# A ninth main slot, other places for the last passed channels, and a reordered ScalarE step in a binary convolution kernel

### Which function is being tuned?

```
P = 128
x_act, x_idle = x[:, :P], x[:, P:]
out = hardtanh(bn1(bconv3x3(x_act, w1)) + x_act)         # bconv: signs of input and of weight
x_idle = x_idle + move0_bias
out = channel_shuffle(concat([out, x_idle]))
x_act2, x_idle2 = out[:, :P], out[:, P:]
out = hardtanh(bn2(bconv3x3(x_act2, w2)) + x_act2)
x_idle2 = x_idle2 + move1_bias
out = channel_shuffle(concat([out, x_idle2]))
```

### What was edited?

- There are nine main slots for eight, and four pass slots for six. The passed channels of the last six images go in pairs into the two halves of the main slots of images 23, 24 and 25, once those have been stored.
- At the start SyncE issues the loads of images 0 to 8 at once, the last of them behind the signs of both weights, where it issued those of images 0 to 4 and the others one a step. The load of the parameters stands behind the first half of image 0.
- The mixed channels of images 0 to 2 are loaded from ScalarE's queue, behind the copy to the high tile.
- Within a step SyncE issues the load of image c + 3 ahead of the passed loads; before, it came behind them. The tables of the passed loads and additions are moved by up to one step in places.
- In a step ScalarE makes the final bias ahead of the passed addition, and the passed addition comes behind the store of the finished image; in the first four and the last steps it stays where it was.

```diff
@@ -33,12 +33,15 @@
 CHUNK = CHUNK_ROWS * SIDE
 BANK = 512
 HPIX = HROWS * SIDE
-MAIN_SLOTS = 8
+MAIN_SLOTS = 9
 HIGH_SLOTS = 2
-PASS_SLOTS = 6
+PASS_SLOTS = 4
 AHEAD = 3
-AHEAD_AT_START = 5
+
+MIXES_AT_START = 3
 PASS_AT_START = 4
+
+LATE = 6
 WARM_UP = 24
 WARM_GAP = 8
 FILL = 12
@@ -105,17 +108,23 @@
 
 
 def high_slot(it, c):
-    return c % HIGH_SLOTS, it * (MAIN_SLOTS // HIGH_SLOTS) + c // HIGH_SLOTS
-
-
-
-
-PASS_LOADS = {1: (4, 5), 2: (6,), 3: (7, 8), 4: (9,), 5: (10,), 7: (11,), 8: (12,), 10: (13,), 11: (14,),
-    13: (15,), 15: (16,), 16: (17,), 18: (18,), 19: (19,), 21: (20,), 23: (21,), 24: (22,), 26: (23,),
-    27: (24,), 28: (25,), 29: (26, 27), 30: (28, 29), 31: (30, 31)}
-PASS_ADDS = {1: (0, 1), 2: (2, 3), 3: (4, 5, 6), 4: (7,), 5: (8,), 6: (9,), 7: (10,), 9: (11,), 10: (12,),
-    12: (13,), 13: (14,), 15: (15,), 17: (16,), 18: (17,), 20: (18,), 21: (19,), 23: (20,), 25: (21,),
-    26: (22,), 28: (23,), 29: (24,), 30: (25,), 31: (26, 27), 32: (28, 29), 33: (30, 31)}
+    return c % HIGH_SLOTS, c // HIGH_SLOTS
+
+
+def late_slot(n):
+
+    late = n - (IMAGES - LATE)
+    return None if late < 0 else (IMAGES - MAIN_SLOTS + late // 2, late % 2)
+
+
+
+
+PASS_LOADS = {2: (4, 5), 3: (6, 7), 4: (8,), 5: (9,), 6: (10,), 7: (11,), 9: (12,), 10: (13,), 12: (14,),
+    13: (15,), 15: (16,), 16: (17,), 18: (18,), 19: (19,), 21: (20,), 22: (21,), 24: (22,), 25: (23,),
+    27: (24,), 28: (25, 26, 27), 29: (28, 29), 30: (30, 31)}
+PASS_ADDS = {1: (0, 1), 2: (2, 3), 3: (4, 5), 4: (6,), 5: (7,), 6: (8,), 7: (9,), 8: (10,), 9: (11,),
+    11: (12,), 12: (13,), 14: (14,), 15: (15,), 17: (16,), 18: (17,), 20: (18,), 21: (19,), 23: (20,),
+    24: (21,), 26: (22,), 27: (23,), 29: (24,), 30: (25,), 31: (26, 27), 32: (28, 29), 33: (30, 31)}
 
 
 def binary_block(nc, x, w1, w2, params, out):
@@ -180,6 +189,8 @@
         high_out = [sem(f"high_out{s}") for s in range(HIGH_SLOTS)]
         pass_in = [sem(f"pass_in{s}") for s in range(PASS_SLOTS)]
         pass_out = [sem(f"pass_out{s}") for s in range(PASS_SLOTS)]
+        late_in = {n: sem(f"late_in{n}") for n in range(IMAGES - LATE, IMAGES)}
+        late_out = {n: sem(f"late_out{n}") for n in range(IMAGES - LATE, IMAGES)}
         s_lanes0 = sem("s_lanes0")
         s_lanes = sem("s_lanes")
         upper_ready = [sem(f"upper_ready{k}") for k in (1, 2)]
@@ -202,18 +213,27 @@
         def rows(tile, first, count, pitch=SIDE):
             return tile[:, first * pitch:(first + count) * pitch]
 
+        def pass_place(n):
+
+            if late_slot(n):
+                home, half = late_slot(n)
+                return rows(main[home % MAIN_SLOTS], half * HROWS, HROWS), late_in[n], late_out[n], 0
+            slot, turn = n % PASS_SLOTS, n // PASS_SLOTS
+            return pass_tile[slot][:, :], pass_in[slot], pass_out[slot], turn
+
         def bank_view(k):
             return conv[k][:, :].rearrange("p (c n) -> p c n", n=BANK)[:, :, 0:CHUNK]
 
         def chunk_view(ap):
             return ap.rearrange("p (c n) -> p c n", n=CHUNK)
 
+        def mixed_channels(n):
+            return x[n:n + 1, P:P + HALF, :].rearrange("o i q -> (o i) q")
+
         block = ctx.enter_context(nc.Block())
 
         @block.sync
         def _(sp):
-            sp.dma_start(par[:, :], params).then_inc(s_par, 16)
-
             def load_act(it, c, reused=True):
                 slot, turn = main_slot(it, c)
                 if reused:
@@ -223,55 +243,61 @@
                 sp.dma_start(main[slot][:, :], src).then_inc(act_in[slot], 16)
 
             def load_pass(n):
-                slot, turn = n % PASS_SLOTS, n // PASS_SLOTS
-                if turn:
-
-                    sp.wait_ge(pass_out[slot], turn * 16)
+                tile, loaded, stored, turn = pass_place(n)
+                if late_slot(n):
+
+                    home = late_slot(n)[0]
+                    sp.wait_ge(main_out[home % MAIN_SLOTS], home // MAIN_SLOTS * 16 + 16)
+                elif turn:
+
+                    sp.wait_ge(stored, turn * 16)
                 src = x[n:n + 1, P + HALF:2 * P, :].rearrange("o i (h q) -> (o i h) q", h=2)
-                sp.dma_start(pass_tile[slot][:, :], src).then_inc(pass_in[slot], 16)
+                sp.dma_start(tile, src).then_inc(loaded, 16)
 
             def load_mix(it, c):
-                slot, turn = main_slot(it, c)
-
-                sp.wait_ge(moved, image(it, c) + 1)
-                src = x[bass.ds(image(it, c), 1), P:P + HALF, :].rearrange("o i q -> (o i) q")
-                sp.dma_start(main[slot][1::2, :], src).then_inc(mix_in[slot], 16)
+                n, slot = image(it, c), main_slot(it, c)[0]
+
+                sp.wait_ge(moved, n + 1)
+                sp.dma_start(main[slot][1::2, :], mixed_channels(n)).then_inc(mix_in[slot], 16)
 
 
             first = x[0:1, 0:P, :].rearrange("o (a i) q -> (o i) a q", a=2)
             split = (HROWS + 1) * SIDE
             sp.dma_start(main[0][:, 0:split], first[:, :, 0:split]).then_inc(s_first, 16)
+            sp.dma_start(par[:, :], params).then_inc(s_par, 16)
             sp.dma_start(raw_w[0], w1).then_inc(s_w[0], 16)
             sp.dma_start(main[0][:, split:PIX], first[:, :, split:PIX]).then_inc(act_in[0], 16)
             load_act(0, 1, reused=False)
             sp.dma_start(raw_w[1], w2).then_inc(s_w[1], 16)
-            for c in range(2, AHEAD_AT_START):
+            for c in range(2, MAIN_SLOTS):
+                if c == MAIN_SLOTS - 1:
+
+                    sp.wait_ge(s_signs[0], 1)
+                    sp.wait_ge(s_signs[1], 1)
                 load_act(0, c, reused=False)
-                load_pass(c - 2)
-            load_pass(PASS_AT_START - 1)
+                if c - 2 < PASS_AT_START:
+                    load_pass(c - 2)
 
             it = 0
             for c in range(IMAGES + 1):
                 leaving = image(it, c - 1)
-                if leaving is not None:
+                if leaving is not None and leaving >= MIXES_AT_START:
                     load_mix(it, c - 1)
+                ahead = c + AHEAD
+                if image(it, ahead) is not None and ahead >= MAIN_SLOTS:
+                    load_act(it, ahead)
                 for n in PASS_LOADS.get(c, ()):
                     load_pass(n)
-                ahead = c + AHEAD_AT_START - 1 if c < MAIN_SLOTS - AHEAD else c + AHEAD
-                if image(it, ahead) is not None and c > 0 and not (c < MAIN_SLOTS - AHEAD and ahead >= MAIN_SLOTS):
-                    if ahead == MAIN_SLOTS - 1:
-
-                        sp.wait_ge(s_signs[0], 1)
-                        sp.wait_ge(s_signs[1], 1)
-                    load_act(it, ahead, reused=ahead >= MAIN_SLOTS)
 
             for s in range(HIGH_SLOTS):
                 sp.wait_ge(high_out[s], 16 * (IMAGES // HIGH_SLOTS))
             for s in range(PASS_SLOTS):
-                sp.wait_ge(pass_out[s], 16 * len(range(s, IMAGES, PASS_SLOTS)))
+                sp.wait_ge(pass_out[s], 16 * len(range(s, IMAGES - LATE, PASS_SLOTS)))
+            for n in late_out:
+                sp.wait_ge(late_out[n], 16)
             for s in range(MAIN_SLOTS):
 
-                sp.wait_ge(main_out[s], 16 * (IMAGES // MAIN_SLOTS + in_halves(IMAGES - MAIN_SLOTS + s)))
+                sp.wait_ge(main_out[s], 16 * sum(1 + in_halves(n) for n in range(s, IMAGES, MAIN_SLOTS)))
 
         @block.vector
         def _(dve):
@@ -546,6 +572,12 @@
                 dst = out[bass.ds(n, 1), :, :, pixels].rearrange("o i (a z) q -> (o i a) z q", z=2)[:, 0, :]
                 act_engine.dma_start(dst, main[slot][:, pixels]).then_inc(main_out[slot], 16)
 
+            def add_passes(c):
+                for n in PASS_ADDS.get(c, ()):
+                    tile, loaded, _, turn = pass_place(n)
+                    act_engine.wait_ge(loaded, turn * 16 + 16)
+                    nc.scalar.activation(tile, tile, ACT.Identity, bias=pass_add).then_inc(pass_added, 1)
+
 
             act_engine.wait_ge(s_chain, 1)
             act_engine.wait_ge(s_first, 16)
@@ -567,6 +599,10 @@
                     act_engine.wait_ge(clipped[0], leaving + 1)
                     nc.scalar.activation(high_tile[slot][:, :], main[main_slot(it, c - 1)[0]][:, :], ACT.Identity,
                                          bias=high_add).then_inc(moved, 1)
+                    if leaving < MIXES_AT_START:
+
+                        act_engine.wait_ge(moved, leaving + 1)
+                        act_engine.dma_start(main[leaving][1::2, :], mixed_channels(leaving)).then_inc(mix_in[leaving], 16)
                 if c > 0 and image(it, c + 1) is not None:
                     lower_signs_of(c + 1)
                 if is_last(leaving):
@@ -574,11 +610,8 @@
                     round_low(1, last, reused=True)
                 if now is not None:
                     round_low(0, now, reused=not isinstance(now, int) or now > 0)
-                for n in PASS_ADDS.get(c, ()):
-                    slot, turn = n % PASS_SLOTS, n // PASS_SLOTS
```

(18 more changed lines are left out.)

### What did one profiled run look like?

How to read it: one execution, slowest core, us unless ns; L and a number is a source line. 1 busy time by engine, 2 the same in 40 slices (tenths; PEclk the granted TensorE clock), 3 DMA queues, 4 the chain that set the end, 5 groups by cost and what they waited for, 6 DMA issues and landing times. The chain is left out here.

```text
span 500.1 us, 6751 instructions
## 1 busy us (share of the span) xinstructions
PE 460.5 (92%) x2628; PEld 254.5 (51%) x2628; DVE 450.2 (90%) x361; ACT 422.1 (84%) x227; POOL 134.6 (27%) x131
## 2 busy tenths in 40 slices
PE   5979799999999999999999999999999999999570
PEld 2445355555555555555555555555555555555330
DVE  4758789999989999999999999999999999899474
ACT  2488969999798989979889989989899989888954
POOL 1011042333322322233332322233332233134220
PEclk9999899999999999999999999999999999999977
DMA  7999999999999999999999999999999999999997
GB/s 304 424 422 424 427 424 428 414 389 408 431 429 420 407 405 409 418 429 378 433 425 399 424 429 389 431 424 425 420 407 427 426 411 427 425 425 425 428 427 323
DMA packets 24428, 206.84 MB, mean 414 GB/s; under 512 B 3296, under 2 KB 3296, under 8 KB 12512
## 3 DMA queue, kind: packets, MB, share of 16 engines
q1 hardware_dynamic: 12352, 103.95, 50.9%
q0 software_dynamic: 7168, 51.38, 24.5%
q10 hardware_dynamic: 4896, 51.38, 24.3%
HBM read 103.95 MB, written 102.76 MB: 413 GB/s over the span
## 5 line engine op out<-in xcount | busy, mean ns | idle before, releaser
L454 PE MATMUL conv<-packed,signs 128*128 128x392 f16 x2304 | 413.1, 335 | 21.6 <-DVE packed L316 11.4
L454 PEld LDWEIGHTS conv<-packed,signs 128*128 128x128 f16 x2304 | 222.5, 98 | 201.5 <-issue 37.3
L633 POOL TENSOR_SCALAR main<-main,t 128x1568 f32<-128x1568 f32 x58 | 94.9, 1636 | 285.0 <-DVE packed L316 279.3
L331 DVE SCALAR_TENSOR_TENSOR main<-conv,t,main 128x1568 f32<-128x1568 f32 x64 | 118.2, 1848 | 5.7 <-PE conv L464 5.2
L323 DVE SCALAR_TENSOR_TENSOR main<-low_conv,t,main 128x1568 f32<-128x1568 f16 x64 | 117.9, 1843 | 4.0 <-ACT low_conv L526 4.0
L526 ACT ACTIVATE low_conv<-conv 128x1568 f16<-128x1568 f32 x64 | 94.1, 1470 | 28.0 <-PE conv L454 27.8
L568 ACT ACTIVATE high<-main,t 128x3136 f32<-128x3136 f32 x32 | 93.1, 2908 | 15.3 <-DVE main L338 15.3
L590 ACT ACTIVATE main<-main,t 128x3136 f32<-128x3136 f32 x30 | 87.0, 2900 | 2.9 <-DVE main L338 2.2
L316 DVE TENSOR_TENSOR packed<-upper,lower 128x1680 f16<-128x1680 f16 x64 | 66.2, 1034 | 7.6 <-issue 0.9
L338 DVE TENSOR_SCALAR main<-main,t 128x3136 f32<-128x3136 f32 (+1 forms) x37 | 67.6, 1828 | 1.4
L534 ACT ACTIVATE upper<-main,t 128x1624 f16<-128x1624 f32 x31 | 50.9, 1641 | 19.3 <-DMA main<-x 18.9
(11 more groups left out here) (43 smaller groups left out, 20.5 us busy)
## 6 DMA issues: line engine op xcount, KB each, us to landing
main<-x SPq DMA_DIRECT2D x31, 1568.0 KB, 13.2
out<-main ACTq DMA_DIRECT2D x30, 1568.0 KB, 12.6
pass<-x SPq DMA_DIRECT2D x32, 784.0 KB, 13.1
main<-x SPq DMA_DIRECT2D x32, 784.0 KB, 10.1
out<-high POOLq DMA_DIRECT2D x32, 784.0 KB, 8.6
out<-pass POOLq DMA_DIRECT2D x32, 784.0 KB, 11.6
out<-main ACTq DMA_DIRECT2D x4, 784.0 KB, 5.2
main<-w SPq DMA_DIRECT2D x2, 576.0 KB, 8.5
```

What stands on the lines that cost most here:

```text
L331: nc.vector.scalar_tensor_tensor(out=x_up, in0=bank_view(buffers(k, n)[0]), scalar=gain[:, k:k + 1], in1=x_up, op0=ALU.mult, op1=ALU.add). ...
L454: ins = nc.tensor.matmul(conv[b][:, chunk * BANK:chunk * BANK + CHUNK], signs[k][:, tap * P:(tap + 1) * P], window[:, :, 0:SIDE], start=(t ...
L633: return nc.gpsimd.tensor_scalar(part, part, high[:, 1:2], low[:, 1:2], ALU.min, ALU.max)
```

### How long did it take before?

| | us |
|---|---|
| median of 3 executions | 503.52 |
| their range | 502.97 to 506.66 |
| the profiled execution, time | 501.85 |
| the profiled execution, span | 500.1 |
| TensorE busy in the span | 460.5 (92%) |
| VectorE busy | 450.2 (90%) |
| ScalarE busy | 422.1 (84%) |
| GpSimd busy | 134.6 (27%) |
| moved by DMA: 206.84 MB, mean rate | 414 GB/s |

### Faster or slower?

The edit cost 2.5% of the run time.

The change makes the kernel slower: 516.68 us in the median (515.89 to 516.98), against 504.38 us for the kernel before beside it. The ratio is 1.0249, with a 95% interval of 1.0208 to 1.029. The profiled execution took 515.89 us and its span is 514.1 us, 14.0 us more than before.

The account below looks back on a forecast made before the run. The prediction took the DMA to bound the kernel. From 503.5 us it took 1.3 us for idle DMA at the end and 0.7 us for a steadier rate, giving 501.5 us, range 498.0 to 505.0.

Parts of the forecast that it names:

- The kernel is bound by its DMA: Whole kernel: the 16 DMA engines are busy nearly throughout, and the change leaves the same 206.84 MB to move.
- removes much of that wait: SyncE's queue: a ninth slot cuts much of the 157.8 us wait for stores of main slots, off the path.
- only where it fills DMA time that was idle: Whole kernel: saved waits count only in idle DMA time, 5.2 us over the first and last 10 us.
- the sum: Whole kernel: 503.5 us less 1.3 and 0.7 us gives 501.5 us.
- TensorE gets going earlier: Start: loads from ScalarE's queue no longer stand behind others, so the middle finishes sooner; no size of its own.
- shorten this: End: passed loads a step earlier shorten VectorE's 4.50 us wait for the last mixed load; the final chain starts sooner.
- The 1.3 us: End: of 2.7 us of idle DMA, 1 to 1.5 us was expected back; 1.3 us entered the forecast.
- The way to a slower end that was named: End: four pass slots and late loads block SyncE's queue, some 5 us, about 508 us; over 1% slower given 0.06.
- The rate of the middle: Over 400 us: steadier queues mend a tenth of the gap from 418 to 426 GB/s, 0.8 us; 0.7 us entered.

Follow-up runs that it names:

- the run with 8.3 us: The changed kernel with the mixed loads of images 28 to 31 issued from ScalarE's queue, behind the copy to the high tile: 508.37 us, ratio 1.0082.

### Why was the prediction wrong?

**The main cause of the outcome.** The changed kernel is 2.5% slower because SyncE asks for loads in bulk in two places, and a small load that an engine needs next then stands behind them in the same in-order queue. At the start the active loads of images 0 to 8 go out at once; a passed load behind them took 24.6 us to land, ScalarE stood 9.29 us in front of it, and TensorE lost 7.78 us. Near the end three passed loads go out in one step; the mixed load of image 28 behind them took 18.6 us to land and VectorE waited 7.90 us. Each time the late copy to the high tile then held back SyncE's next loads, and the DMA ran with too little to do. With images 5 to 8 loaded one a step the kernel took 511.21 us, with the passed loads of the end one step later 507.99 us, and with both 503.12 us, 0.9999 times the kernel before (0.9968 to 1.003): the two account for all of the loss.

**"The kernel is bound by its DMA": right before the change.** The DMA share is at 1.0 but for the first and last 10 us, and no byte was added.

**The ninth slot "removes much of that wait", and the wait is off the path: right.** The active loads' wait for stores of main slots, 157.8 us in the kernel before, is gone from the trace of the changed kernel. With the two losses undone the ninth slot is still there, and the time is level.

**Savings in waits count "only where it fills DMA time that was idle": the step that failed.** The step was read one way only: the sum had two small gains and nothing for a wait that the new orders add. A busy DMA stays busy only while loads and stores keep being released, and in this kernel the release hangs on compute: each mixed load waits for a ScalarE copy, and each store for the engine that finishes its tile. TensorE was busy for 98.0 to 99.5% of the time from 200 to 400 us in the kernel before, so a stall in compute can't be caught up quickly: the changed kernel was 7.2 us behind at the copy of image 4 and still 5.2 us behind at those of images 16 and 29. A stall of 8 us therefore opens idle time in the DMA: from 70 to 110 us the rate fell from 422 to 330 GB/s, from 440 to 490 us from 426 to 344 GB/s, worth some 8.7 and 9.6 us.

**"TensorE gets going earlier" at the start: right up to 61 us, then lost.** With the mixed loads of images 0 to 2 in a queue of their own, VectorE's wait of 2.87 us for one of them went, and a run of matmuls that began at 64.30 us in the kernel before began at 61.41 us. But the passed loads did not get such a queue, and ScalarE waits for those in program order. The next stall of TensorE, 7.78 us, took more than was won, and the copy of image 3 came 6.2 us later than before. The prediction didn't ask what stood behind the nine active loads. Those of images 6 to 8 took 40 to 47 us to land.

**Passed loads a step earlier "shorten this", the wait of 4.50 us for the last mixed load: right for that wait, wrong for the time.** VectorE's wait for the last mixed load did fall, to 2.02 us:

```profile
486.18 1.06 DVE L317 TENSOR_SCALAR upper<-main,t 128x1624 f16<-128x1624 f32 x1 [2.02 <-DMA main<-x]
```

The prediction saw the passed loads leave the place ahead of the last mixed load, and not that they enter the place ahead of the mixed load of image 28, for which VectorE then waited 7.90 us. With the last passed loads put back by one step, the wait for the last mixed load was 4.74 us again, and the kernel was 8.7 us faster for it. Moved in this way alone in the kernel before, they cost 0.87% (0.55 to 1.18%). The 1.3 us that the sum took off for idle DMA at the end did not come: the share of the last 10 us is 0.74, where it was 0.73.

**The way to a slower end that was named, late loads blocking SyncE's queue on stores of images 23 to 25 for about 508 us: the right queue, the wrong blocker.** SyncE's passed loads waited 7.9 us in all for stores of main slots, 3.8 us at the longest. With the late slots kept, the loss at the end went when the last passed loads came one step later (507.99 us) and also when only the last four mixed loads had another queue (508.37 us). With no late slot, but the passed loads in one clump, there was a loss: 507.68 us against 503.96 us.

**The rate of the middle: right in kind.** From 110 to 440 us it rose from 417 to 422 GB/s, some 3.9 us. The sum allowed 0.7 us. It is a gain that the two holes swallow, and with both losses undone the kernel is still only level at 503.12 us, so the runs don't show it as a gain of the whole.

**What stays open.** With images 5 to 8 loaded one a step ScalarE still waited 4.38 us for a passed load. Whether the four pass slots, which make load 4 wait for a store until about 44 us, are to blame for that rest wasn't tried on its own. They can't be the whole of the 9.29 us: ScalarE asked for load 4 at 60.0 us, and the active loads issued ahead of it in the same queue landed only by 64.8 us. It is open too why the clump of passed loads costs 8.7 us in the changed kernel (516.68 against 507.99 us) and only 3.7 us in the kernel before.

### What carries over to other kernels?

Where the DMA is saturated and loads go out in order, "earlier" for one load is "later" for each one that is issued behind it: for every load that is moved, look up the next load in the same queue that an in-order engine waits for, and what that engine's stall releases late. Keep a load that is needed within a step out of the queue that fills ahead, or spread the filling over steps. Loads that are finished early don't by themselves leave the DMA idle at the end: with the passed loads just as early and the last four mixed loads in another queue, it kept 415 GB/s from 440 to 490 us.

### What was not expected of the hardware?

The time from issue to landing of the same 784 KB load goes with what stands ahead of it in its queue: 8.3 us, 9.9 us and 18.6 us for the mixed load of image 28 with the DMA share at 1.0 around it each time. With one queue full of loads the other one was served as fast as ever: in the run with 8.3 us all seven mixed loads issued from ScalarE's queue took 8.2 to 9.6 us.

TensorE's clock adds to a stall. TensorE ran no matmul from 68.75 to 76.53 us. The granted clock was still 1.00 from 69 to 72 us and fell within the stall: 0.50 from 75 to 78 us and 0.53 from 78 to 81 us, the lower of its two levels, 1.2 GHz of 2.4, for nearly all of that time. The first four matmuls on TensorE's return took 1.49 us, where 0.83 us is usual:

```profile
75.00:78.00 3.00, 1.48 (x5) 0.73 (x6) 0.00 (x0) 3.00 (x3) 1.16 (x1) 0.50 0.94 393
78.00:81.00 3.00, 3.00 (x12) 1.35 (x10) 2.95 (x2) 2.81 (x2) 0.58 (x1) 0.53 0.60 84
81.00:84.00 3.00, 3.00 (x19) 1.71 (x18) 2.19 (x3) 1.82 (x2) 0.51 (x1) 1.00 0.66 205
```

In the second window, busy throughout at the lower clock, 12 matmuls are recorded, in the third 19.
